# Five result buffers, scaling on ScalarE and all stores on SyncE in a convolution stage

## The edit

`og` gets one buffer for each unit of a supergroup; for that `wT`, `d4`, `wmx` and `wsq`, which are used only before the stage's loop, share its place. ScalarE scales the convolution out of PSUM into `og`, one instruction for each image, or for each image and row group in the fifth unit; it does so for the unit before, after it has normalised a unit's windows. VectorE keeps the sum. SyncE issues all 16 stores of a unit, where ScalarE issued 4 and SyncE 12.

```diff
@@ -221,17 +221,18 @@
         band, o = carve(o, OUT_Y)
         pick, o = carve(o, OUT_Y)
         inside, o = carve(o, 1)
-        wT, o = carve(o, 2, G, C)
-        d4, o = carve(o, 2, P, B)
-        wmx, o = carve(o, G, K7 * K7)
-        wsq, o = carve(o, G, K7 * K7)
         toep, o = carve(o, 2, NY, CG, K7, OUT_Y)
         boxw, o = carve(o, 2, SG, OUT_Y)
         xw, o = carve(o, UNITS, CG * B, W)
         y, o = carve(o, 2, CG * B, XP)
         s2, o = carve(o, 2, CG * B, XP)
         s4, o = carve(o, 2, CG * B, XP)
-        og, o = carve(o, 2, NY, B, W)
+        wT, spare = carve(o, 2, G, C)
+        d4, spare = carve(spare, 2, P, B)
+        wmx, spare = carve(spare, G, K7 * K7)
+        wsq, spare = carve(spare, G, K7 * K7)
+        og, o = carve(o, UNITS, NY, B, W)
+        assert spare <= o
         l1v, o = carve(o, 16, G, B)
         l1s, o = carve(o, 10, G)
         mrow, o = carve(o, 2, B)
@@ -342,7 +343,7 @@
         rest_done = sem("rest_done")
         scaled = sem("scaled")
         summed = sem("summed")
-        og_stored = [sem(f"og_stored{i}") for i in range(2)]
+        og_stored = [sem(f"og_stored{i}") for i in range(UNITS)]
 
         wqk = wc.rearrange("p k (m c) -> p k m c", c=P)
         xr = x.rearrange("b (g p) h w -> b p g (h w)", p=P)
@@ -383,14 +384,14 @@
         def rows_turned_by(i, k):
             return [r for r in range(rows_of(i)[0], RB) if (6 * r + 5) // 4 == k]
 
-        def result_rows(m, k, s, c, b):
+        def result_rows(m, k, c, b):
             if k < NY:
                 n = OUT_Y
                 dst = out[b, bass.ds(m * SG + (CG * k + c), 1), 0:LAST_Y].rearrange("a (r j) w -> (a j) r w", r=NY)
             else:
                 n = H - LAST_Y
                 dst = out[b, bass.ds(m * SG, SG), LAST_Y:H].rearrange("(r c) j w -> c j r w", c=CG)[c]
-            return dst, og[WIN_Y * c:WIN_Y * c + n, s, :, b, :]
+            return dst, og[WIN_Y * c:WIN_Y * c + n, k, :, b, :]
 
         def supergroups(eng, body, ahead=False):
             with eng.Fori(0, NSG // 2 - ahead) as k:
@@ -604,14 +605,14 @@
                         load_window(m + 1, k)
                     sp.wait_ge(summed, m * UNITS + (k + 2))
                     sp.sem_inc(passed, 1)
-                    for c in range(CG - 1):
+                    for c in range(CG):
                         for b in range(B):
-                            dst, src = result_rows(m, k, (par * UNITS + k) % 2, c, b)
-                            sp.dma_start(dst, src).then_inc(og_stored[(par * UNITS + k) % 2], 16)
+                            dst, src = result_rows(m, k, c, b)
+                            sp.dma_start(dst, src).then_inc(og_stored[k], 16)
 
             supergroups(sp, units, True)
-            for s in range(2):
-                sp.wait_ge(og_stored[s], 16 * SG * (NSG * UNITS // 2 + 1))
+            for k in range(UNITS):
+                sp.wait_ge(og_stored[k], 16 * SG * (NSG + 1))
 
 
         @block.gpsimd
@@ -949,29 +950,30 @@
                                 scale, bias = (chl[:, v, bass.ds(m, 1), c, b] for v in range(2))
                             ins = A(y[:, s, B * c + b, PAD:PAD + W], xw[:, k, B * c + b, :], ACT.Identity, bias=bias, scale=scale)
                     ins.then_inc(yw_ready, 1)
-                    if half is None and par == 0 and k < 2:
+                    if k > 0:
+                        scale_sums(m, k - 1)
+                    elif half is not None or par > 0:
+                        scale_sums(m - 1, UNITS - 1)
+
+            def scale_sums(m, k):
+
+                act.wait_ge(conv_done, m * UNITS + (k + 1))
+                act.wait_ge(og_stored[k], m * (16 * SG) + 16 * SG)
+                act.sem_inc(passed, 1)
+                for b in range(B):
+                    if k < NY:
+                        ins = A(og[:, k, :, b, :], ps[:, 0:NY, W * b:W * (b + 1)], ACT.Copy, scale=so[:, bass.ds(m * NY + k, 1), b])
                         continue
-
-                    act.wait_ge(summed, m * UNITS + k)
-                    act.sem_inc(passed, 1)
-                    if k >= 2:
-                        store(m, k - 2, s)
-                    else:
-                        store(m - 1, UNITS + k - 2, s)
-
-            def store(m, k, s):
-                for b in range(B):
-                    dst, src = result_rows(m, k, s, CG - 1, b)
-                    act.dma_start(dst, src).then_inc(og_stored[s], 16)
+                    for r in range(NY):
+                        ins = A(og[:, k, r, b, :], ps[:, r, W * b:W * (b + 1)], ACT.Copy, scale=so[:, bass.ds(m * NY + r, 1), b])
+                ins.then_inc(scaled, 1)
 
             for odd in range(2):
                 units(odd, odd, None, False)
             with act.Fori(0, NSG // 2 - 1) as j:
                 for odd in range(2):
                     units(j * 2 + (2 + odd), odd, j, False)
-            for k in range(UNITS - 2, UNITS):
-                act.wait_ge(summed, NSG * UNITS - UNITS + (k + 2))
-                store(NSG - 1, k, (UNITS + k) % 2)
+            scale_sums(NSG - 1, UNITS - 1)
 
 
         @block.tensor
@@ -1550,8 +1552,8 @@
             dve.sem_inc(rest_done, 2)
             dve.sem_inc(scaled, 1)
             dve.sem_inc(summed, 1)
-            for s in range(2):
-                dve.sem_inc(og_stored[s], 16 * SG)
+            for k in range(UNITS):
+                dve.sem_inc(og_stored[k], 16 * SG)
 
             def box_sums(u, s):
 
@@ -1572,19 +1574,11 @@
             def units(m, par, half, last):
                 for k in range(UNITS):
                     s = (par * UNITS + k) % 2
-                    if k < NY:
-                        gain = so[:, bass.ds(m * NY + k, 1)].unsqueeze(3).broadcast_to([P, NY, B, W])
-                    else:
-                        gain = so[:, bass.ds(m * NY, NY)].unsqueeze(3).broadcast_to([P, NY, B, W])
-                    conv, rest = (ps[:, bank:bank + NY, :].rearrange("p r (b w) -> p r b w", b=B) for bank in (0, NY))
-                    dve.wait_ge(conv_done, m * UNITS + (k + 1))
-                    dve.wait_ge(og_stored[s], half * (16 * SG * UNITS) + 16 * SG * ((par * UNITS + k) // 2 + 1))
-                    dve.sem_inc(passed, 1)
-                    V.tensor_tensor(og[:, s], conv, gain, ALU.mult).then_inc(scaled, 1)
+                    rest = ps[:, NY:2 * NY, :].rearrange("p r (b w) -> p r b w", b=B)
                     dve.wait_ge(rest_done, m * UNITS + (k + 3))
                     dve.wait_ge(scaled, m * UNITS + (k + 2))
                     dve.sem_inc(passed, 1)
-                    V.tensor_tensor(og[:, s], og[:, s], rest, ALU.add).then_inc(summed, 1)
+                    V.tensor_tensor(og[:, k], og[:, k], rest, ALU.add).then_inc(summed, 1)
                     if k == 0 and not last:
 
                         box_weights(m + 1, 1 - par)
```

## The program it belongs to

```python
x = x + _L0_conv_ref(_gn(x), ...)
# layer 1, on the group-normalised x of shape (b, c, h, w):
x_w = gelu(x_avg @ w_avg.T + b_avg + x_max @ w_max.T + b_max)   # (b, c)
xr = (x_w[:, :, None] * w_mix[None]).reshape(b, c, 7, 7)
Gx = sqrt(sum(xr * xr, axis=(2, 3), keepdims=True))
Nx = Gx / (Gx.mean(axis=1, keepdims=True) + 1e-6)
kern = gamma[None] * (xr * Nx) + beta[None]
out = conv7x7_depthwise(x, kern)       # one filter for each image and channel
x = x + out
```

## Where the time went without the edit

| what | value |
|---|---|
| time, median of 3 runs | 8247.1 us (8246.33 to 8247.72) |
| time of the profiled execution | 8251.63 us |
| span of that profile | 8249.7 us |
| PE busy | 6967.2 us (84%) |
| DVE busy | 7218.6 us (88%) |
| ACT busy | 4897.4 us (59%) |
| POOL busy | 5087.4 us (62%) |
| DVE L1583 (scaling), x120 | 274.7 us busy, 329.5 us idle ahead of it, of that 272.5 for stores to `out` |
| PE L1235 (matmuls of the last stage), x34560 | 1402.4 us busy, 424.9 us idle ahead |

### Its profile

How to read it: one execution, slowest core, us unless ns; L and a number is a source line. 1 busy time by engine, 2 the same in 40 slices (tenths; PEclk the granted TensorE clock), 3 DMA queues, 4 the chain that set the end, 5 groups by cost and what they waited for, 6 DMA issues and landing times.

```text
span 8249.7 us, 175111 instructions
## 1 busy us (share of the span) xinstructions
PE 6967.2 (84%) x61474; PEld 3785.4 (46%) x61474; DVE 7218.6 (88%) x6148; ACT 4897.4 (59%) x7937; POOL 5087.4 (62%) x1788
## 2 busy tenths in 40 slices
PE   4999897979889797999987979999888777777777
PEld 2555454445545444455554445555544344444444
DVE  5999997979999987999997979999967777777777
ACT  2777774457777633777775447777743444434343
POOL 3888881058888600888883048888800566666665
PEclk7999998989999998999998989999999888888888
DMA  4111115911101187111113931111056555555554
GB/s 163 44 41 46 44 39 173 309 56 47 46 39 46 52 261 221 43 44 46 46 39 110 308 116 47 46 44 43 31 182 207 129 144 146 146 138 147 144 141 127
DMA packets 658331, 874.35 MB, mean 106 GB/s; under 512 B 48944, under 2 KB 444208, under 8 KB 641328
## 3 DMA queue, kind: packets, MB, share of 16 engines
q1 hardware_dynamic: 602288, 839.73, 32.5%
q10 hardware_dynamic: 55296, 25.19, 1.2%
HBM read 562.74 MB, written 301.99 MB: 105 GB/s over the span
## 4 chain that ended last, share of the span: by engine, by line
issue 48%; DVE 20%; SPq 18%; PE 11%; ACT 2%; POOL 1%; DVEq 1%; ACTq 0%; DMA 0%; POOLq 0%
SPq L610 14%; DVE ps L1354 13%; PE ps L1030 4%; PE ps L1156 3%; SPq L585 3%; DVE arena L1354 2%; PE ps L1043 1%; PE ps L1050 1%; DVE var L1330 1%; DVE arena L1473 1%; DVE arena L1479 1%; SPq L574 1%; DVE arena L1486 1%; ACT ps L770 1%; DVE arena L1464 1%
## 5 line engine op out<-in xcount | busy, mean ns | idle before, releaser
L1354 DVE SCALAR_TENSOR_TENSOR ps<-arena,dw,ps 128x1024 f32<-128x1024 f32 (+1 forms) x3136 | 3802.1, 1274 | 208.0 <-ACT ps L770 191.3
L1030 PE MATMUL ps<-arena 128*128 128x512 f32 x6912 | 3179.2, 601 | 69.4 <-ACT arena L759 55.1
L661 POOL TENSOR_TENSOR arena<-arena 128x1024 f32<-128x1024 f32 (+1 forms) x1024 | 2405.1, 2349 | 636.2 <-ACT arena L781 579.6
L1030 PEld LDWEIGHTS ps<-arena 128*128 128x128 f32 x6912 | 1259.0, 193 | 1335.4 <-issue 1221.4
L1235 PE MATMUL ps<-arena 32*26 32x512 f32 x34560 | 1402.4, 692 | 424.9 <-issue 339.1
L950 ACT ACTIVATE arena<-arena 128x128 f32<-128x128 f32 x1920 | 753.3, 482 | 1052.8 <-PE ps L1235 1024.2
L632 POOL TENSOR_TENSOR arena<-arena 128x1536 f32<-128x1536 f32 x128 | 440.3, 3441 | 1389.4 <-ACT arena L740 1389.4
L1235 PEld LDWEIGHTS ps<-arena 32*26 32x26 f32 x34560 | 746.4, 105 | 1080.9 <-issue 900.0
L1156 PE MATMUL ps<-arena 128*128 128x512 f32 x2304 | 1052.1, 603 | 5.5 <-ACT arena L892 5.5
L759 ACT ACTIVATE arena<-ps,bias_u 128x512 f32<-128x512 f32 x1152 | 780.5, 678 | 356.8 <-PE ps L1030 356.4
L692 POOL TENSOR_TENSOR arena<-arena 128x2143 f32<-128x2143 f32 x120 | 555.0, 4625 | 669.0 <-ACT arena L950 669.0
(11 more groups left out here) (142 smaller groups left out, 6731.7 us busy)
## 6 DMA issues: line engine op xcount, KB each, us to landing
arena<-in_x SPq DMA_DIRECT2D x224, 768.0 KB, 5.7
arena<-in_x SPq DMA_DIRECT2D x64, 1536.0 KB, 6.5
arena<-v_scratch SPq DMA_DIRECT2D x128, 768.0 KB, 6.7
x_scratch<-arena SPq DMA_DIRECT2D x384, 256.0 KB, 3.5
v_scratch<-arena SPq DMA_DIRECT2D x180, 512.0 KB, 2.6
arena<-x_scratch SPq DMA_DIRECT2D x288, 256.0 KB
out<-arena SPq DMA_DIRECT2D x1152, 52.0 KB
arena<-in_toep SPq DMA_DIRECT2D x96, 364.0 KB, 6.4
```

The source lines that it names most:

```text
L661: nc.gpsimd.tensor_tensor(acc, acc, part, ALU.add).then_inc(pool_step, 1)
L1030: ins = mm(ps[:, 4 + t % 2, :], wc[:, k, P * m:P * (m + 1)], xin[:, odd, k, TILE * j:TILE * (j + 1)], start=(k == 0), stop=(k == G - 1))
L1354: V.scalar_tensor_tensor(out=dst if last else acc, in0=ubuf[:, m, r0 + dy:r1 + dy, dx:dx + W], scalar=dw[:, m, 3 * dy + dx:3 * dy + dx + 1 ...
```

## Forecast, written ahead of the run

The prediction took SyncE's queue to bound the last stage: four more stores at 3.6 us a unit, 435 us over 120 units, with some gaps filled, gave 8247 + 400 = about 8650 us, range 8440 to 8820.

## On the chip

The edit cost 1.5% of the run time.

| what | before | after |
|---|---|---|
| time, median of 4 runs | 8247.41 us (8246.33 to 8250.05) | 8372.1 us (8369.76 to 8382.81) |
| ratio, 95% interval | | 1.0152 (1.0138 to 1.0165) |
| profiled execution / its span | 8251.63 / 8249.7 us | 8382.81 / 8381.0 us |
| supergroup of the last stage, mean of 21 in the trace | 76.0 us | 82.5 us |
| end of the stage, from SyncE's first store after the last window load to its last issue | 62.95 us | 46.25 us |

The kernel became slower by 125 us. A supergroup is measured here from SyncE's first load of convolution weights to the next one's. 23 supergroups at 6.5 us more are 150 us, and the end of the stage gave 17 back; that comes to 133 us, near the 131 us between the two spans.

A forecast was written before the change was run, and what follows sets the result against it.

The forecast's parts named there:

- SyncE sets the pace: Last stage, 6700 to 8200 us: SyncE's queue paces units of 15.15 us, its issues holding 82% of the chain.
- The work taken off VectorE and the five buffers don't shorten that list: Last stage: 2.29 us a unit off VectorE and results waiting in five buffers leave SyncE's list as long.
- With more buffers the window loads come late, behind stores: SyncE's queue in the last stage: the backlog grows until window loads come late behind stores; no size given.
- Four more stores cost 4 us in four units of five: SyncE's added stores: 1.0 us each where held up, 2 us in the fifth unit; 3.6 us a unit, 435 over 120.
- unhindered price: SyncE's four added stores at 6.07/12 = 0.5 us each, as where not held up: 243 us in all.
- range's low end: Whole kernel: the lowest time in the forecast range, 8440 us.
- filled gaps: SyncE's timeline in the last stage: some small gaps get filled, the 435 us of added stores entering the forecast as 400.
- The DMA engines are 18% to 30% busy while stores are held up: Held-up stretches of SyncE's stores: at this DMA load, removing ScalarE's traffic is not expected to speed up SyncE's.
- The strongest way to the other side: Queues share the hold-up, sixteen stores take what twelve and four took: unit about 13 us, about 8000 us; faster 0.13.

## Review

### Why the prediction had the direction and missed the size

The main cause of the 125 us: SyncE's instruction stream, which already paced the last stage, got four more stores for each unit. The supergroup of five units grew from 76.0 to 82.5 us. With those four stores put back on ScalarE and the rest of the change kept, the kernel took 8236.46 us, 0.22% less than before; with the stores moved and nothing else, 8400.25 us, 1.76% more.

- SyncE sets the pace. Right. Its issues held 82% of the chain in the stage before and 82% after, and moving stores alone reproduced the loss.
- The work taken off VectorE and the five buffers don't shorten that list. Right in 23 of 24 supergroups: with these two parts alone a supergroup took 76.2 us, for 76.0 before. The exception was not foreseen: at the end of the stage, after the last window load, SyncE's 72 stores were out in 45.0 us for 62.95. The units were no faster there; with five buffers fewer of them were left to compute at that point, three for five.
- With more buffers the window loads come late, behind stores. Right: from 6700 to 8200 us ScalarE waited 609 us for them, where before it had waited 877 us for TensorE. That cost nothing by itself: with the stores put back it still waited 531 us for them, at 76.2 us a supergroup.
- Four more stores cost 4 us in four units of five, at 12.16/12 = 1.0 us a store. This is the step that failed. Twenty stores a supergroup lengthened SyncE's groups by 8.1 us, 0.40 us a store, and the supergroup by 6.5 us, 1.3 us a unit where 3.6 was forecast. 1.0 us was a mean that holds a fixed wait: a window load of 29 rows went through one DMA engine, 0.314 us a row, 9.1 us a unit, and SyncE's issue stood still for part of that time (about 6 us, 12.16 less 6.07), with twelve stores behind it or with sixteen. With the load cut into 16 and 13 rows in the kernel before, twelve stores took about 7 us for about 12, and the kernel 8078.52 us for 8256.06. A store added to a held-up group cost 0.2 us in the second and third units, 0.4 in the fourth and 0.6 in the first; that part of its issue falls into time in which SyncE would have stood anyway is the likely reason, but no run shows it.
- At the unhindered price of 0.5 us a store the four would cost 243 us, and the range's low end of 8440 us lay 193 us above the time before. Both were too high as well: 0.40 us a store makes 187 us over 23 supergroups, from which come off 37 us that SyncE spent less on loads and gaps (the forecast had taken off some 35 for filled gaps) and the 17 us at the end; that leaves 133, near the 131 between the profiled spans.
- The DMA engines are 18% to 30% busy while stores are held up, so ScalarE's traffic, once gone, will not speed up SyncE's. The low share was read as room. One engine of 16 was moving the rows of the 29-row load without a break, and the question that the low share should have raised, which transfer uses a single engine, leads to the fixed wait. SyncE's groups did grow with ScalarE's traffic gone, but no run shows whether they would have grown more beside it.
- The strongest way to the other side, that sixteen stores take on SyncE what twelve and four took on two queues, did not come about, but it was nearer than the 1.0 us a store: 13.0 us for 12.1 in the third unit. What it gave TensorE and VectorE, about 13 us a unit, was near: with the load cut, where SyncE's issues no longer lead, a unit took 13.7 us.

Two groups in the trace before gave the hint at once: the fifth unit's twelve stores at 6.07 us against 12.16 us in the others. Both have twelve issues of nearly the same size; what differs is the load ahead of them. A price that doubles with what stands in front of it is not a price of the store.

### What to carry to other kernels

Work out what a queue's issue costs at the margin, from two groups of different length or from an unhindered group, and take what is left for a wait with a cause of its own. Where DMA issues stand still while the DMA share is near 1/16, look for a transfer that runs on one engine: a row count that no number from 2 to 16 divides (here 29) is the first suspect, and a cut into two transfers was worth 2.1% here, more than either part of the change. Work taken off a busy engine brought nothing while another engine's list set the period, in 23 of 24 supergroups here. More buffers let the compute engines run ahead of that list, which paid once, at the end, when less was left to compute.

### What the runs showed of the hardware

A DMA of 29 rows of 8 KB moved at 25 to 28 GB/s on one engine, while three DMAs of 32 such rows moved at up to 243 GB/s. Behind one such load SyncE's stores took up to 3.5 us each to issue, while ScalarE issued its own at 0.3 to 0.4 us.

Between 6700 and 7900 us the mean granted clock of TensorE, which is at 0.50 or 1.00 (1.2 or 2.4 GHz) in most windows above, was 0.85 before and 0.91 with the load cut. TensorE was busy for 927 and 981 of the 1,200 us, and a matmul of the stage took 695 and 645 ns. So part of what the cut brought may be a faster TensorE; how much is not shown.

VectorE's adds of two operands in SBUF took 2.39 us alone and mostly 5.71 us beside GpSimd's adds. Timeline before, then after:

```profile
7406.42 4.43 POOL L692 TENSOR_TENSOR arena<-arena 128x2143 f32<-128x2143 f32 x1 [4.71 <-ACT arena L950]
7407.38 5.71 DVE L1565 TENSOR_TENSOR arena<-arena 128x2138 f32<-128x2138 f32 x1
```

```profile
7469.54 3.76 POOL L696 TENSOR_TENSOR arena<-arena 128x2141 f32<-128x2141 f32 x1 [0.18 <-POOL arena L693]
...
7475.98 2.39 DVE L1567 TENSOR_TENSOR arena<-arena 128x2138 f32<-128x2138 f32 x1
```

In the rows before, VectorE's add ends 2.24 us after GpSimd's, close to its 2.39 us alone, as if it had waited for GpSimd's and then run; no run tests that. In the kernel after, the two engines meet less often: the mean of this add fell from 4.44 to 3.06 us between 6700 and 8200 us. That is part of VectorE's 408 us less, of which the scaling itself was 274.7, and it brought nothing either, as VectorE did not set the pace.
